# Filter jobs moved out of LayerNorm, paired maxima, scatters among gathers and evenly spread refills in a two-layer graph network

## The diff under test

- The filter jobs: none within LayerNorm (ten before), 10 ahead of the first pass (24 before), five to each quad (four before).
- Wf2 and bf2 are loaded in their own column order. VectorE had sorted Wf2 into four blocks and split bf2 into three bfloat16 rows; now the bias is split by GpSimd in a layout by columns and turned by four small matmuls, and the multiplications of the second layer read the filters with a stride of two.
- The maxima: one matmul for each pair of chunks with 16 output columns, in place of two with 8 each, and three subtractions and exponentials in place of six. Two copies set up the paired operand.
- The 80 scatters for the second layer's slots: 17 stand among the gathers of the second pass, one after every fourth gather from the 23rd on; the other 63 follow it. Before, all 80 followed it.
- The refills of the filter buffers: spread evenly over 70 chunks, where one had followed each of 44 gathers in a row.
- In the second layer the product that is kept for later (`vector_kept`) is written one chunk later on VectorE, and a gathered buffer is given back after it.
- Some semaphores of the first pass are merged, and the loads that the filter jobs need are issued in another order.

```diff
@@ -44,10 +44,11 @@
         JOBS += [("W", g, 0), ("W", g, 1)] + [("T", g + 2, 0)] * more + [("W", g, 2), ("W", g, 3)] + [("H", g + 2, 0)] * more
-    FIRST_JOBS, EARLY_JOBS, QUAD_JOBS = 10, 34, 4
+    FIRST_JOBS, EARLY_JOBS, QUAD_JOBS = 0, 10, 5
     WS = 3
...
     XR = 6
+    SCATTER_EVERY = 4
     QB = 15
...
@@ -234,16 +234,16 @@
-        BROWS = 65
+        BROWS = 3
         bf2 = sb("bf2", [BROWS, FW], BF16)
         ones_b = sb("ones_b", [BROWS, P], BF16)
-        wfr = mc_all[:, :]
+        cm2 = sb("cm2", [P, PAIRS, 2, H])
         zero_w = sb("zero_w", [P, 512], BF16)
...
         w2sv = sb("w2sv", [P, 2, C])
-        bfraw = cmax_all[0:1, :]
-        bf2_part = cmax_all[0:1, :].bitcast(BF16)[:, 0:4 * C]
+        bf_col = sb("bf_col", [P, FW // P])
+        bf_parts = sb("bf_parts", [P, FW // P, BROWS], BF16)
@@ -321,15 +321,13 @@
-        def mx_rows(n):
-
-            b, z = n // 2, n % 2
-            p0, p1 = QB * b, min(QB * (b + 1), PAIRS)
-            return logit[:, 2 * p0 + z:2 * p1:2, :]
-
-        def mx_banks(n):
-
-            return (6, 7, 4, 5, 2, 3)[n]
+        def mx_rows(b):
+
+            return logit[:, 2 * QB * b:2 * min(QB * (b + 1), PAIRS), :]
+
+        def mx_bank(b):
+
+            return (6, 4, 2)[b]
@@ -355,14 +353,18 @@
+        def refilled(c):
+
+            return max(0, min(CH - WR, (c - XR) * (CH - WR) // (CH - XR - 8)))
+
         def vector_kept(c):
...
-            a = min(EARLY_JOBS + k * QUAD_JOBS + half * (QUAD_JOBS // 2), len(JOBS))
-            return range(a, min(a + QUAD_JOBS // 2, len(JOBS)))
+            a, b = [min(EARLY_JOBS + (2 * k + half + n) * QUAD_JOBS // 2, len(JOBS)) for n in range(2)]
+            return range(a, b)
@@ -393,12 +395,11 @@
-            fill(0)
             for a, b in pieces(EP):
...
                 sp.dma_start(rcut[a:b], A["edge_weight"].rearrange("(p c) -> p c", p=EP)[a:b]).then_inc(S("ld_f"), 16)
-            sp.dma_start(wfr, A["L1_gnn_Wf2"][:, 0:4 * C]).then_inc(S("ld_wf2"), 16)
-            sp.dma_start(bfraw, A["L1_gnn_bf2"][0:4 * C].rearrange("(a n) -> a n", a=1)).then_inc(S("ld_wf2"), 16)
+            sp.dma_start(wf2[:, :], A["L1_gnn_Wf2"][:, 0:FW]).then_inc(S("ld_wf2"), 16)
+            fill(0)
             for t in range(NT):
@@ -507,20 +508,16 @@
-            def scatter_edges(k, w):
-
-                pool.wait_ge(S("packed"), k + 1)
-                pool.wait_ge(S(f"filled{k}"), 16)
-                for c in range(EC):
-                    pool.indirect_dma_start(
-                        out=slots_dram[k][:, :], out_offset=bass.IndirectOffsetOnAxis(ap=pos[:, k, c:c + 1], axis=0),
-                        in_=pack[k][:, c, :], in_offset=None).then_inc(S(f"scattered{k}"), 16)
+            def scatter_column(k, c):
+
+                pool.indirect_dma_start(
+                    out=slots_dram[k][:, :], out_offset=bass.IndirectOffsetOnAxis(ap=pos[:, k, c:c + 1], axis=0),
+                    in_=pack[k][:, c, :], in_offset=None).then_inc(S(f"scattered{k}"), 16)
...
             pool.memset(zero_w[:, :], 0.0)
-            pool.memset(bf2[:, :], 0.0)
             pool.memset(ones_b[:, :], 1.0)
@@ -541,8 +538,17 @@
                                         pattern=[[-1, P]], channel_multiplier=1))
+            pool.memset(cm2[:, :, :, :], 0.0)
+            pool.wait_ge(S("ld_bf2"), 16)
+            for part in range(BROWS):
+                link(pool.tensor_copy(out=bf_parts[:, :, part], in_=bf_col[:, :]))
+                if part < BROWS - 1:
+                    link(pool.tensor_tensor(out=bf_col[:, :], in0=bf_col[:, :], in1=bf_parts[:, :, part], op=ALU.subtract))
             pool.sem_inc(S("edge_consts"), 1)
-            scatter_edges(0, W0)
+            pool.wait_ge(S("packed"), 1)
+            pool.wait_ge(S("filled0"), 16)
+            for c in range(EC):
+                scatter_column(0, c)
@@ -566,16 +572,18 @@
             pool.wait_ge(S("slots_ready"), 1)
+            pool.wait_ge(S("packed"), 2)
+            pool.wait_ge(S("filled1"), 16)
             for c in range(CH0):
...
                                         ).then_inc(S(f"v_in{c % VR // 2}"), 16)
-
-            scatter_edges(1, W1)
-
-
+                if c >= VR and (c - VR) % SCATTER_EVERY == 0:
+                    scatter_column(1, (c - VR) // SCATTER_EVERY)
+            for c in range(-(-(CH0 - VR) // SCATTER_EVERY), EC):
+                scatter_column(1, c)
             reload(1)
@@ -598,18 +606,24 @@
                 if c >= XR:
-                    pool.wait_ge(S("m_done"), c - XR + 1)
+                    pool.wait_ge(S("read_done"), c - XR + 1)
                 pool.indirect_dma_start(
...
                 ).then_inc(S(f"x_in{c % XR // 2}"), 16)
-                if c >= XR and c - XR + WR < CH:
-                    filters_in(c - XR + WR)
+                for n in range(refilled(c), refilled(c + 1)):
+                    filters_in(WR + n)
...
             link = Chain(act, "act_chain")
+            act.dma_start(bf1[:, :], A["L1_gnn_bf1"].rearrange("(p a) -> p a", a=1)).then_inc(S("ld_wf1"), 16)
+            act.wait_ge(S("edge_ids"), 1)
+            for j in range(4):
+                act.dma_start(wf1[j * NRBF:(j + 1) * NRBF, j, :], A["L1_gnn_Wf1"]).then_inc(S("ld_wf1"), 16)
+            act.dma_start(bf_col[:, :], A["L1_gnn_bf2"][0:FW].rearrange("(b p) -> p b", p=P), allow_slow_non_contiguous=True
+                          ).then_inc(S("ld_bf2"), 16)
             for i, name in enumerate(("L0_gnn_ln1_g", "L0_gnn_ln1_b", "L0_gnn_ln2_g", "L0_gnn_ln2_b")):
@@ -620,10 +634,6 @@
             ]
-            act.dma_start(bf1[:, :], A["L1_gnn_bf1"].rearrange("(p a) -> p a", a=1)).then_inc(S("ld_wf1"), 16)
-            act.wait_ge(S("edge_ids"), 1)
-            for j in range(4):
-                act.dma_start(wf1[j * NRBF:(j + 1) * NRBF, j, :], A["L1_gnn_Wf1"]).then_inc(S("ld_wf1"), 16)
             for dst, src in small_loads:
...
@@ -665,19 +680,14 @@
                     if last is not None:
-                        act.wait_ge(S("z_exp"), last + 1)
-                        act.activation(za, za, ACT.Ln, bias=1.0).then_inc(S("z_ln"), 1)
-
-            act.preload_act_table_set("natural_log_exp_and_others")
+                        logarithm(last)
+
             act.wait_ge(S("ld_wf1"), 80)
             act.wait_ge(S("ld_f"), 32 * EDGE_PIECES)
-            filter_jobs(range(3))
+            act.wait_ge(S("bias_ps"), 1)
+            act.activation(bf2[:, :], PS[0:BROWS, 5, :], ACT.Copy).then_inc(S("bias_sb"), 1)
             sqrt_var(1)
-            act.preload_act_table_set("natural_log_exp_and_others")
-            filter_jobs(range(3, 5))
             sqrt_var(2)
-            act.preload_act_table_set("natural_log_exp_and_others")
-            filter_jobs(range(5, FIRST_JOBS))
             act.wait_ge(S("ld_small"), 96)
...
@@ -732,9 +742,11 @@
-            for n in range(2 * MXB):
-                act.wait_ge(S("shifted"), n + 1)
-                act.activation(mx_rows(n), mx_rows(n), ACT.Exp).then_inc(S("exp_done"), 1)
+            act.wait_ge(S("mc_done"), 1)
+            act.activation(cm2[P // 2:, :, 1, :].rearrange("p c h -> p h c"), cmax[P // 2:, :, :], ACT.Copy).then_inc(S("cm_sb"), 1)
+            for b in range(MXB):
+                act.wait_ge(S("shifted"), b + 1)
+                act.activation(mx_rows(b), mx_rows(b), ACT.Exp).then_inc(S("exp_done"), 1)
...
@@ -785,7 +797,7 @@
                 for i in range(3):
-                    ins = act.activation(M[:, c % 3, 2 + i, :], M[:, c % 3, 0, :], ACT.Copy, scale=unit(c, i))
+                    ins = act.activation(M[:, c % 3, 1 + i, :], M[:, c % 3, 6, :], ACT.Copy, scale=unit(c, i))
                 ins.then_inc(S("tu_done"), 1)
@@ -900,20 +912,6 @@
             dve.wait_ge(S("consts"), 7)
-            chunk_tiles(0)
-
-            dve.wait_ge(S("ld_wf2"), 32)
-            for b, at in enumerate((2 * C, 0, 1, 2 * C + 1)):
-                for dst, src in ((wf2, wfr), (bf2_rest, bfraw)):
-                    link(dve.tensor_copy(out=dst[:, b * C:(b + 1) * C], in_=src[:, at:at + 2 * C - 1:2]))
-            dve.wait_ge(S("edge_consts"), 1)
-            for part in range(3):
-                link(dve.tensor_copy(out=bf2_part, in_=bf2_rest))
-                link(dve.tensor_copy(out=bf2[32 * part:32 * part + 1, :], in_=bf2_part))
-                if part < 2:
-                    link(dve.tensor_tensor(out=bf2_rest, in0=bf2_rest, in1=bf2_part, op=ALU.subtract))
-            dve.sem_inc(S("wf2_done"), 1)
-
             H_AT = [n for n, (kind, _, _) in enumerate(JOBS) if kind == "H"]
...
@@ -951,9 +951,7 @@
             link(dve.tensor_scalar(H0[:, :], H0[:, :], 0.0, None, ALU.max))
-            hidden(0)
             row_stats(h0)
-            hidden(1)
             normalise(2, h0, hn, "hn1")
@@ -1006,9 +1004,10 @@
-            hidden_of(range(FIRST_JOBS, (FIRST_JOBS + EARLY_JOBS) // 2))
+            hidden(0)
+            hidden(1)
             slot_data(0)
```

(91 more changed lines are left out.)

## The program it belongs to

```python
h = relu(layernorm(x))                       # first layer, H = 8 heads of 64
q, k, v = split(layer_norm(h) @ Wqkv + bqkv)
a  = einsum('ehd,ehd->eh', q[src] * D ** -0.5, k[dst]) + edge_attr_8 + edge_attr_8_n2
sa = segment_softmax(a, dst)                 # exp(a - segment_max(a)[dst]) / segment sum
agg = segment_sum(v[src] * sa, dst)
h1 = h + agg @ Wo + bo
x  = x + h1 + gelu(layer_norm(h1) @ W1 + b1) @ W2 + b2

h  = relu(layernorm(x))                      # second layer, C = 128
xs, xv = h[:, :C] @ Win_s, h[:, C:].reshape(N, C, 3) by Win_v
W  = ((softplus(edge_attr_20 @ Wf1 + bf1) - log 2) @ Wf2 + bf2) * edge_weight   # the filters, 512 of 768 columns are used
u  = edge_attr_3 / norm(edge_attr_3)
m_s = stack(xs[dst] * Y0, (xv[dst] . u) * Y1 / sqrt(3)) * W[:, :256]     # interleaved (f, 2)
m_v = stack(xs[dst] * u * Y1, xv[dst] * Y0) * W[:, 256:512]              # interleaved (f, 2), 3 components
agg = segment_sum([m_s, m_v], src)
x  = x + [S, V]      # projections of agg by W1_s, W1_v, softplus on S, then W2_s, W2_v
```

## Where the time went without the edit

| | |
|---|---|
| time, median of 3 runs | 923.04 us (920.96 to 925.11) |
| the profiled execution | 929.08 us, its span 927.3 us |
| TensorE matmul (PE) busy | 742.9 us, 80% |
| VectorE (DVE) busy | 500.6 us, 54% |
| ScalarE (ACT) busy | 316.5 us, 34% |
| GpSimd (POOL) busy | 558.7 us, 60% |
| mean granted TensorE clock | 0.934 of full speed |
| indirect DMAs of GpSimd (queue q0) | 69.11 MB, 28.3% of 16 engines' span |

### One profiled run, no edit

How to read it: one execution, slowest core, us unless ns; L and a number is a source line. 1 busy time by engine, 2 the same in 40 slices (tenths; PEclk the granted TensorE clock), 3 DMA queues, 4 the chain that set the end, 5 groups by cost and what they waited for, 6 DMA issues and landing times.

```text
span 927.3 us, 9984 instructions
## 1 busy us (share of the span) xinstructions
PE 742.9 (80%) x3012; PEld 438.0 (47%) x3018; DVE 500.6 (54%) x1373; ACT 316.5 (34%) x710; POOL 558.7 (60%) x556
## 2 busy tenths in 40 slices
PE   0479769799999599999989933999576565899996
PEld 0257434366665385555457721444233232433785
DVE  7933641478877238886530000132476666799655
ACT  0451742667776200000421210000254444587012
POOL 5887772777777017777886784760477777653000
PEclk9999999999999759999999975999698989799999
DMA  9420694655669606665023004770366666553001
GB/s 234 126 39 4 221 303 149 159 138 157 167 160 329 207 16 191 197 189 158 4 38 92 3 3 127 208 210 11 111 183 189 186 185 190 169 149 113 1 1 56
DMA packets 61478, 124.52 MB, mean 134 GB/s; under 512 B 20756, under 2 KB 25157, under 8 KB 60176
## 3 DMA queue, kind: packets, MB, share of 16 engines
q0 software_dynamic: 28560, 69.11, 28.3%
q1 hardware_dynamic: 26522, 54.18, 18.3%
q10 hardware_dynamic: 6344, 0.59, 0.6%
HBM read 85.40 MB, written 38.25 MB: 133 GB/s over the span
## 4 chain that ended last, share of the span: by engine, by line
PE 44%; POOL 19%; DVE 12%; DMA 10%; issue 8%; ACT 6%; SPq 0%; DVEq 0%; ACTq 0%; POOLq 0%
POOL slots_dram L515 10%; PE PS L1490 8%; PE PS L1431 7%; PE PS L1275 5%; POOL ARENA L602 4%; PE PS L1533 4%; PE PS L1310 4%; DMA s_table<-ARENA 3%; DMA w_table<-WP 2%; DMA ARENA<-x_table,slots 2%; PE PS L1418 2%; PE PS L1334 2%; POOL BIG L589 2%; DVE ARENA L1203 2%; PE PS L1273 2%
## 5 line engine op out<-in xcount | busy, mean ns | idle before, releaser
L515 POOL DMA_INDIRECT slots_dram<-BIG,pos x160 | 193.6, 1210 | 70.9 <-issue 64.4
L1520 PE MATMUL PS<-ARENA,O 128*128 128x512 f32 x168 | 105.8, 715 | 58.8 <-ACT ARENA L788 58.7
L602 POOL DMA_INDIRECT ARENA<-x_table,slots x84 | 89.7, 1068 | 78.1 <-DMA x_table<-ARENA 38.4
L562 POOL DMA_INDIRECT logit<-s_table,gidx x88 | 85.6, 973 | 36.6 <-issue 26.6
L1490 PE MATMUL PS<-BIG,ARENA 128*128 128x512 f32 x160 | 72.7, 610 | 30.3 <-DMA BIG<-in_L_gnn_W_dram 30.3
L1431 PE MATMUL PS<-ARENA,O 128*128 128x512 f32 x176 | 95.8, 637 | 1.0 <-DVE ARENA L1106 1.0
L1275 PE MATMUL PS<-wf,WO 128*125 128x512 f32 x160 | 87.7, 630 | 10.2 <-DVE WO L922 10.2
L788 ACT ACTIVATE ARENA<-ARENA,slots 128x128 f32<-128x128 f32 x252 | 81.9, 388 | 7.1 <-DVE ARENA L1191 7.0
L572 POOL DMA_INDIRECT ARENA<-v_table,gidx x48 | 51.0, 1062 | 54.7 <-DVE ARENA L1106 43.4
L665 ACT ACTIVATE WP<-PS,rcut 125x512 f32<-125x512 f32 x80 | 55.3, 691 | 72.6 <-PE PS L1275 59.9
L1057 DVE TENSOR_REDUCE cmax_all<-PS 128x8 f32<-128x1024 f32 x44 | 53.9, 1224 | 35.7 <-PE PS L1360 35.4
(11 more groups left out here) (291 smaller groups left out, 1374.3 us busy)
## 6 DMA issues: line engine op xcount, KB each, us to landing
w_table<-WP SPq DMA_DIRECT2D x80, 224.0 KB
BIG<-in_L_gnn_W_dram SPq DMA_DIRECT2D x17, 256.0 KB, 2.6
s_table<-ARENA SPq DMA_DIRECT2D x3, 1280.0 KB
s_table<-ARENA SPq DMA_DIRECT2D x3, 1220.0 KB
slots_dram<-BIG,pos POOLq DMA_INDIRECT x160, 2.6
BIG<-in_L_gnn_W_dram SPq DMA_DIRECT2D x5, 512.0 KB, 3.6
w_table<-WP SPq DMA_DIRECT2D x80, 26.0 KB
BIG<-in_L_gnn_Wqkv_dram SPq DMA_DIRECT2D x4, 512.0 KB, 12.2
```

Source lines behind the costliest of these rows:

```text
L515: pool.indirect_dma_start(out=slots_dram[k][:, :], out_offset=bass.IndirectOffsetOnAxis(ap=pos[:, k, c:c + 1], axis=0), in_=pack[k][:, c, ...
L562: pool.indirect_dma_start(out=logit[:, c, :], out_offset=None, in_=s_table[:, :], in_offset=bass.IndirectOffsetOnAxis(ap=gidx[:, 2, c:c + ...
L602: pool.indirect_dma_start(out=xg[:, c % XR, :, :].rearrange("p j f -> p (j f)"), out_offset=None, in_=x_table[:, :], in_offset=bass.Indire ...
L1520: pe.matmul(scatter_bank(tile), O[:, c % 4, :], M[:, c % 3, 1:5, :].rearrange("p m f -> p (m f)"), start=False, stop=False)
```

## Measured

Slower: a run takes 2.8% more time than it did.

The changed kernel takes 951.93 us (median of 4 runs, 943.04 to 960.49); the kernel before, run beside it, takes 922.34 us (920.96 to 925.11). The ratio is 1.0285, 95% interval 1.0191 to 1.0379; it leaves out the disturbed execution of 960.49 us, without which the median is 947.76 us. The profiled executions lie closer together, 943.04 us against 929.08 us, with spans of 941.3 and 927.3 us: the one of the changed kernel is its fastest, and the one of the kernel before took longer than any timed execution of it (927.86 us at most, in all the runs here).

What follows compares the result with a forecast made beforehand. The prediction took TensorE to bound the first pass and GpSimd to limit the aggregation and the second layer's gathers. Its terms, 5 - 9 - 3 - 12 = -19 us, gave 904 us, range 890 to 917.

Steps and rivals of the forecast that it cites:

- The pass starts 15 us sooner: First pass: starts some 15 us sooner, but 24 more jobs at about 0.95 us add 22 us; ends about 5 us later.
- Half of the 176 maxima passes go: Maxima products, 317 to 342 us: half of 176 matmul passes of about 0.11 us go, minus 9 us.
- Scatters among gathers trade places: Aggregation: 17 scatters change places with gathers on GpSimd, delay its end by about 20 us, just fit; minus 3 us.
- Evenly spread refills: Second layer: gathers spread over 70 chunks at 2.2 us each, 154 us in place of 166, minus 12 us.
- The way to the slower side: Aggregation: TensorE about 65% busy, its clock drops, end 40 us late instead of 20, about 926 us; slower given 0.06.

## Review

### Why the prediction was wrong

Forecast were 904 us, 890 to 917, as the sum of +5, -9, -3 and -12 us; measured were 951.93.

**The main cause: the bias matmul of the filter jobs contracts 3 rows in place of 65.** The change packs the three bfloat16 parts of the bias into adjacent rows, which looks like a saving. But the 3-row matmul stands between matmuls of 125 to 128 rows, and neither its weight load nor the next one runs ahead any more: an output job takes 1.41 us of the engine in place of 1.08, and there are 80 of them, most of them in the first pass, where that engine is the limit. With 65 rows put back alone the changed kernel took 922.65 us; with 3 rows put alone into the kernel before it took 943.5 us in place of 923.01, and with 64 rows the changed kernel took 942.39 us. The effect is about 20 us in these runs. By what the Trainium skill says in "TensorEngine Tiling (Array Packing)", section Key Properties, a change of the tiling mode drains the engine, and its section Tiling Modes has modes of 128, 64 and 32 rows. The jump between 65 rows (922.65 us) and 64 (942.39 us) agrees with it. That the engine changes its mode here is not in the trace; the trace shows the late weight loads.

With this undone the changed kernel was as fast as the one before (ratio 0.9992), and not 19 us faster, so the forecast had a second error of that size. By the starts in its profile, against those before, this form ended the first pass 9.5 us later where 5 were forecast, gained 0.1 us at the maxima where 9 were, 3.6 us up to the second feed-forward product where 3 were, 2.7 us from there to the second layer's pass where nothing was, and 7.9 us in that pass where 12 were. These come to 4.7 us less, by which the two profiled spans differ; the medians are the same.

Step by step:

- *The pass starts 15 us sooner and 24 more jobs at 0.95 us lengthen it by 22 us, so it ends 5 us later.* Here the prediction failed. The price of a job was taken from the trace of before, and the changed shape of the bias matmul was passed over. It raised the price not only of the 24 moved jobs but of every output job in the pass: the pass took 172.3 us in place of 132.9, 39.4 more and not 22, and its end (the start of the maxima) came 31.5 us later. With 65 rows put back the end came 9.5 us later: the pass started 11.4 us sooner (173.3 against 184.7 us), was 19.0 us longer (151.9 against 132.9), and another 1.9 us went by before the maxima (6.3 against 4.4). So without the short contraction this stage is a small loss, as forecast.
- *Half of the 176 maxima passes go, minus 9 us.* Failed: the stage took 18.7 us against 21.1, and 21.0 us in the run with 65 rows. Before, the two products of a pair lay in different halves of the array's rows and overlapped, 106 ns for each pass at a granted clock of 0.50. The full-height ones at the same clock took about 210 (18.5 us for 88, in the run with 65 rows). In the changed kernel the 88 took 16.1 us, because the clock was 0.80 over the first 4.5 us, with 33 passes in them and not 22; so the 2.4 us that the stage gained there are no gain of the pairing. When the kernel before did the products of the lower half of the rows first and then those of the upper half, 15 pairs at a time, a pass took 186 ns and the kernel 938.75 us in place of 922.39. The number of instructions was halved and their overlap was lost. The Trainium skill, in "TensorE: Matmul & The Clock Gate", Part 3, says that matmuls in different row groups run at the same time; this trace agrees, with 106 ns for a pass against 186.
- *Scatters among gathers trade places, delay the second pass by 20 us, just fit, and save 3 us.* Right. The pass took 121.6 us instead of 96.6, 25 us more and not 20, and the stretch from its start to the second feed-forward product took 3.1 us less. With the scatters put back behind the pass the kernel with 65 rows took 2.8 us more. Before, the second product waited for weights whose load followed the last scatter and took 6.9 us; in the changed kernel this load was issued at 587.8 us, so by estimate the weights were there at about 595, while the first product ended at 597. The second product now waits for the first, by some 2 us, and a slower matmul engine in this stretch now costs time.
- *Evenly spread refills, minus 12 us.* Right in kind: the second layer's pass took 187.6 us against 197.4, so -9.8, and 189.5 us with 65 rows. No run isolates it from the new order of VectorE's work and the strided reads of the filters.
- *The way to the slower side: the matmul engine only 65% busy in the second pass, its clock drops, and the time is 926 us.* It named the wrong cause. The engine was busy 107.8 of 126 us there, the clock fell only to 0.89, from 434 to 498 us, and the pass was 25 us longer, as in the kernel with 65 rows, where putting the scatters back took it from 121 to 96 us.

What stays open: the changed kernel's executions of 943.04, 947.76 and 956.1 us spread more than those of its form with 64 rows, which took 941.26 to 943.88 us and shows the same profile (spans of 941.3 and 941.4 us). The execution of 956.1 us had a mean granted clock of 0.923, which may account for it; but that of 947.76 us had 0.944, more than the 0.936 of the one of 943.04. So the clock doesn't explain the remaining 5 us or so between the medians, and nothing here does.

### What to carry to other kernels

When a change alters the shape of a matmul, price it anew, even if it gets smaller: a short contraction among full-height ones can cost more than the zeros it saves. Here it paid to keep it at over 64 rows. And before halving a count of small matmuls, see by the distance of their starts whether pairs already run side by side.

### What the runs showed of the hardware

- A bfloat16 matmul of 3 or 64 rows and 512 columns between matmuls of 125 to 128 rows added 0.33 us to a job of 1.08 us at the full clock; one of 65 rows didn't.
- Half-height float32 matmuls that alternate between the two halves of the rows took 106 ns each at a granted clock of 0.50; in one half at a time 186 ns at 0.50 to 0.55; full-height ones about 210 ns at 0.50.
- From 153 to 180 us, around the filter jobs ahead of the first pass, the granted clock was 1.00 in the kernel before, with 22.98 us busy, and 0.50 in the changed kernel, with 19.78 us. With 34 jobs of the 3-row form there it was 0.61 from 147 to 216 us, though the engine was busy 60.25 of 69 us. The 3-row form alone doesn't bring this about: put into the kernel before, it left the clock at 1.00 from 155 to 185 us, with the engine busy 26.88 us.
